# A graph network on one NeuronCore: its middle node stage written out step by step, the three parts of a step on different steps, and the identity added into the skip's weights

## The chip, the cores and the metric

The kernel runs on one core of a Trainium2 chip. The time is the device time of one execution in microseconds (us), as the median of three runs. The five engines are TensorE (PE in the rows; PEld is its weight load), VectorE (DVE), ScalarE (ACT), GpSimd (POOL) and SyncE (SP). They run side by side and meet at semaphores.

## What is computed

Two layers of graph attention over 12,500 nodes and 400,000 edges, each with a residual and a layer norm. The change lies between the two layers, in the part that works on nodes. There, from the sums that the first layer left, come the normalized rows `x1`, and from these the inputs of the second layer:

```python
# end of layer 0: out = segment_sum(weighted) with the softmax's denominator beside it
x = _layernorm(x + out.reshape(N, OUT_C) + bias)
# start of layer 1, for every node
q = (x @ Wq + bq).reshape(n, H, C)      # used as q / sqrt(C)
k = (x @ Wk + bk).reshape(n, H, C)
v = (x @ Wv + bv).reshape(n, H, C)
...
conv = agg.reshape(n, D) + x @ Wskip + bskip
h = _ln(conv + x, g1, b1)               # so conv + x needs x @ Wskip + bskip + x
```

D is 128, H is 8 and C is 16.

## The kernel before

Everything is fp32 but for q, which is stored as three bf16 parts whose sum is q (`PARTS = 3`). Nodes stand in 99 blocks of 128 rows, one row per partition. The kernel is a row of stages, each with its own code on each engine and a barrier behind it: constants, `project0`, `gat_layer` (the edges of layer 0), `middle` (nodes), `edge_layer` (the edges of layer 1) and `finish`.

`middle` takes three blocks at a time (`NBLK = 3`), so it has 33 steps. A step loads `agg` (the sums and, in column C of each head, the denominator) and `xin` (the rows of x), both [128, 3, ...], and stores to `kv_table` and `node1` (skip plus x1, and x1) and `q_table`. On VectorE it computes the denominator's reciprocal, the product with the sums (`att`), adds bias (`attb`) and x (`y`), then statistics and aggregates of the norm. ScalarE takes the square root. VectorE takes its reciprocal and normalizes into the second half of `node`. TensorE turns the three blocks (three transposes to `p_t`, here "the turn"), ScalarE copies them to `x1t`, and TensorE multiplies each block by the 128x512 weights `wcat1` (q, k, v and skip side by side) into one PSUM bank each, `p_w[b]` (here "the product"; the trace shows two matmuls of TensorE per block). VectorE adds the bias and takes the result apart in three pieces per bank: `kv`, `q`, and the first half of `node`. It then adds x1 to the skip (L934) and splits q into its three bf16 parts: cast, subtract, cast, subtract, cast (L392 and L399, helpers).

What sets the order: each engine's instructions run in the order of its own code. VectorE's `step(s, p)` works on two steps: the norm's first part of step s+1, the additions of step s, the normalization of s+1, and the rest of s. TensorE does turn and product of one step in a row. `staggered` and `over_ring` write the first and last steps out and leave the rest to a hardware loop with three steps in its body. Loads are on SP's queue, all three stores on POOL's. `k.wcat1` and `k.bcat1` are scaled for q once, ahead of the first step.

## Time and profile before

| what | value |
|---|---|
| median of three runs | 8898.0 us (8897.6 to 8899.66) |
| the profiled execution | 8899.66 us, of which its span 8898.0 us |
| `middle`, from its first load to the next stage's first instruction | 4137.77 to 4491.06 us of the span |
| mean granted TensorE clock over the span | 0.746 of 2.4 GHz |
| busy over the span | PE 80%, DVE 70%, ACT 45%, POOL 68% |

Spans and busy times come from one profiled execution. The shares over the whole span are means over stages of different kinds; the stage of the change is some 4% of the span, so its own stretch has to be read. In a timeline row stand the start in us from the span's start, the length, the engine, the line, the operation, what it writes and reads, the shape, and in brackets how long the engine had been idle and what ended that. A row with x3 merges three instructions. A "clock" is TensorE's granted clock as a share of 2.4 GHz: 0.50 is 1.2 GHz, 1.00 is 2.4 GHz.

### The profile page before, as it was taken

The page shows a single profiled execution, that of the slowest core. Times are in us where ns is not written, and L with a number is a line of the kernel's source. Part 1 is how long each engine was busy: PE and PEld are TensorE (multiplying, and loading weights), DVE is VectorE, ACT ScalarE, POOL GpSimd, SP SyncE. Part 2 cuts the span into 40 slices and gives each one's busy share as a digit, 9 for nine tenths or more (in the row PEclk, how much of TensorE's full clock was granted, in tenths as well). Part 3 has the DMA queues.
Part 4 walks back from the last instruction along what each step waited for, and adds up shares of the span by engine and source line. Part 5 has one row for each costly group of instructions (what it writes and reads, how often), then busy time and mean ns, then how long its engine had stood idle before and what let it go on. Part 6 is the DMA issues. An engine that isn't in the chain of part 4 may idle for free. (4 is left out here: it accounts for less than half of the span.)

```text
span 8898.0 us, 299165 instructions
## 1 busy us (share of the span) xinstructions
PE 7089.5 (80%) x77340; PEld 5927.0 (67%) x77340; DVE 6271.2 (70%) x22084; ACT 3982.9 (45%) x11797; POOL 6091.7 (68%) x6608
## 2 busy tenths in 40 slices
PE   2666666666677777776679999999999999999966
PEld 2555555555666666664257777888888888888854
DVE  4444444444444444456978888999999999999977
ACT  0322222333333333332045555666666666666644
POOL 1777777777777777774267777777777777777600
PEclk6555555555555555555689999999999999999988
DMA  6333333333333333334455566666666666666622
GB/s 161 77 75 75 76 75 75 76 76 76 76 77 77 77 77 78 78 78 99 145 159 167 171 171 170 173 173 174 175 175 177 177 178 178 177 179 177 169 67 60
DMA packets 1242172, 1101.28 MB, mean 124 GB/s; under 512 B 542070, under 2 KB 1080198, under 8 KB 1241468
## 3 DMA queue, kind: packets, MB, share of 16 engines
q0 software_dynamic: 263024, 684.84, 28.2%
q1 hardware_dynamic: 910334, 391.91, 16.4%
q10 hardware_dynamic: 68750, 23.83, 1.1%
q8 instruction: 22, 0.36, 0.0%
q14 instruction: 42, 0.34, 0.0%
HBM read 916.07 MB, written 183.64 MB: 124 GB/s over the span
## 5 line engine op out<-in xcount | busy, mean ns | idle before, releaser
L587 POOL DMA_INDIRECT g_rows<-table,g_index x3136 | 2975.7, 949 | 1001.8 <-issue 882.9
L587 POOL DMA_INDIRECT e_rows<-kv_table,e_index x3136 | 2972.0, 948 | 957.3 <-issue 923.0
L674 PE MATMUL g_p_sum<-g_wgt,g_hot_f 128*128 128x136 f32 x7040 | 1918.8, 454 | 106.6 <-DVE g_wgt L760 22.5
L674 PEld LDWEIGHTS g_p_sum<-g_wgt,g_hot_f 128*128 128x128 f32 x7040 | 1637.3, 330 | 337.2 <-DVE g_wgt L760 275.3
L647 ACT CAST g_hot_f<-g_hot 128x512 f32<-128x512 bf16 x880 | 543.9, 618 | 2616.1 <-DVE g_hot L638 2613.6
L655 PE MATMUL g_p_hot<-k_ident_b,g_hot 128*128 128x128 bf16 x3520 | 534.9, 307 | 1198.7 <-DVE g_hot L638 1197.9
L655 PEld LDWEIGHTS g_p_hot<-k_ident_b,g_hot 128*128 128x128 bf16 x3520 | 302.7, 130 | 1273.2 <-DVE g_hot L638 1272.3
L735 DVE TENSOR_TENSOR g_score<-g_rows,g_p_tgt 128x32 f32<-128x32 f32 x880 | 163.5, 186 | 1260.8 <-POOLq L81 894.0
L1254 PE MATMUL e_p_sum<-e_wgt,e_hot_f 128*128 128x136 f32 x7040 | 1013.1, 287 | 2.3 <-DVE e_wgt L1184 2.3
L743 DVE SCALAR_TENSOR_TENSOR g_acc<-g_acc,g_unit,g_p_sum 128x136 f32<-128x136 f32 x880 | 312.5, 355 | 851.5 <-PE g_p_sum L674 821.5
L1254 PEld LDWEIGHTS e_p_sum<-e_wgt,e_hot_f 128*128 128x128 f32 x7040 | 881.8, 191 | 2.6 <-issue 2.6
L1158 DVE TENSOR_TENSOR e_ke<-e_rows,e_p_e 128x512 f32<-128x512 f32 x880 | 604.7, 687 | 231.1 <-POOLq L81 182.7
L1326 PE MATMUL e_p_q<-e_qblk,e_hot_t 128*128 128x128 bf16 x10560 | 738.0, 220 | 0.0
L1233 ACT ACTIVATE e_hot_f<-e_p_y,k_ones 128x512 f32<-128x512 f32 x880 | 604.4, 687 | 165.9 <-PE e_p_y L1304 135.6
L1326 PEld LDWEIGHTS e_p_q<-e_qblk,e_hot_t 128*128 128x128 bf16 x10560 | 667.9, 98 | 10.2
L638 DVE TENSOR_SCALAR g_hot<-k_iota_b,g_rel 128x128 bf16<-128x128 bf16 x3520 | 665.7, 263 | 0.1
L1285 PE MATMUL e_p_e<-k_we,e_attr 64*128 64x128 f32 x7040 | 631.0, 297 | 7.6 <-DVE e_ve L1165 3.7
L760 DVE TENSOR_TENSOR g_wgt<-g_rows,g_p_w 128x544 f32<-128x544 f32 x880 | 626.1, 711 | 0.4 <-ACT g_p_w L786 0.4
L1184 DVE TENSOR_TENSOR e_wgt<-e_ve,e_p_sum 128x544 f32<-128x544 f32 x880 | 622.8, 708 | 0.6 <-ACT e_p_sum L1222 0.6
L1285 PEld LDWEIGHTS e_p_e<-k_we,e_attr 64*128 64x128 f32 x7040 | 468.3, 187 | 220.6 <-issue 218.6
L1228 ACT ACTIVATE e_hot_t<-e_p_x,k_ones 128x512 bf16<-128x512 f32 x880 | 603.6, 686 | 15.7 <-PE e_p_x L1278 15.7
L1237 ACT ACTIVATE e_last_hot<-e_p_x,k_ones 128x512 bf16<-128x512 f32 x880 | 598.1, 680 | 0.2 <-PE e_p_x L1311 0.2
(201 smaller groups left out, 14618.1 us busy)
## 6 DMA issues: line engine op xcount, KB each, us to landing
e_attr<-in_attr_t SPq DMA_DIRECT2D x880, 128.0 KB
e_qblk<-q_table SPq DMA_DIRECT2D x880, 96.0 KB
agg<-g_acc SPq DMA_DIRECT2D x880, 68.0 KB
agg<-e_acc SPq DMA_DIRECT2D x880, 68.0 KB
g_rows<-table,g_index POOLq DMA_INDIRECT x3136
e_rows<-kv_table,e_index POOLq DMA_INDIRECT x3136
g_cols<-in_dst_cols SPq DMA_DIRECT2D x880, 2.0 KB
g_tblk<-tgt SPq DMA_DIRECT2D x880, 6.0 KB
```

Source lines behind the costliest of these rows:

```text
L587: nc.gpsimd.indirect_dma_start(out=self.rows[:, (slot + 1) % RING, t, :], out_offset=None, in_=self.table, in_offset=bass.IndirectOffsetOn ...
L638: last = nc.vector.tensor_scalar(u.hot[:, p, t, :], k.iota_b[:, :], u.rel[:, p, t:t + 1], None, ALU.is_equal)
L655: last = nc.tensor.transpose(u.p_hot[:, t, :], u.hot[:, p, t, :], k.ident_b[:, :])
L674: last = nc.tensor.matmul(u.p_sum[p % banks][:, :, :].rearrange("p h c -> p (h c)"), u.hot_f[:, p, t, :], u.wgt[:, p, t, :, :].rearrange(" ...
L760: nc.vector.tensor_tensor(u.wgt[:, p, :, :, :], rows[:, bass.ds(slot, 1), :, 0:AGG].rearrange("p o t (h c) -> p (o t) h c", h=H), p_w[p % ...
L1158: nc.vector.tensor_tensor(ke[:, c, :, :], here[:, :, 0:D], p_e[:, :, :], ALU.add).then_inc(ke_done, 1)
L1184: nc.vector.tensor_tensor(wgt[:, p, :, :, :], ve[:, p % 4, :, :, :], p_w.unsqueeze(3).to_broadcast([P, TILES, H, HC]), ALU.mult).then_inc( ...
L1228: nc.scalar.activation(hot_t[:, n4, :, :], p_x[:, :, :], ACT.Relu, bias=one).then_inc(hot_t_done, 1)
L1233: nc.scalar.activation(hot_f[:, n3, :, :], p_y[:, :, :], ACT.Relu, bias=one).then_inc(hot_f_done, 1)
L1254: nc.tensor.matmul(p_sum, hot_f[:, q, t, :], wgt[:, q, t, :, :].rearrange("p h c -> p (h c)"), start=(t == 0), stop=False)
L1285: last = nc.tensor.matmul(p_e[:, 2 * r + i, 0:D], attr[rows, n4, i, :], k.we[rows, cols], start=True, stop=True)
L1326: last = nc.tensor.matmul(p_q[:, t, :], hot_t[:, n3, t, :], qblk[:, n3, i, :], start=(i == 0), stop=(i == PARTS - 1))
```

## The change

`middle` no longer has loops: a class `Nodes` has a method for each piece of work, and each engine's code calls them for all 33 steps, written out. The pieces of one pass s belong to different steps. VectorE does the front of the norm for s+2 (the bias for s+3), the additions after the product for s, the first subtraction of q's split for s and the second for s-1. TensorE does the product for s+1 and then the turn for s+2. ScalarE takes over q's three casts and the normalization itself (an activation with `rstd` as scale and `shift`, minus mean times `rstd`, as bias), beside the square root and the copy.

The identity is added to the skip's columns of `wcat1` once, so that the product gives the skip plus x1, and the addition of L934 is gone. The result of a bank is no longer taken apart: one addition of 128x512 writes it to `rows`, where q, k, v, skip and x1 stand side by side, and the stores read pieces of it. The product has two sets of three PSUM banks in turn. x is loaded five steps ahead into six buffers, the sums four steps ahead into three. The store of q moves from POOL's queue to SP's.

```diff
+class Nodes:
...
+    def load_x(self, eng, j):
+        if j >= self.xs:
+            eng.wait_ge(self.x1_done, j - self.xs + 1)
+        if j >= NBLK:
+            eng.wait_ge(self.xb_done, j - NBLK + 1)
+            gate(eng, self.sp_passed)
+        eng.dma_start(self.x[:, j % self.xs, :, :], step_rows(self.x_rows, j)).then_inc(self.x_in[j % NBLK], 16)
+
+    def load_sums(self, eng, j):
+        if j >= self.aggs:
+            eng.wait_ge(self.y_done, j - self.aggs + 1)
+            gate(eng, self.sp_passed)
+        eng.dma_start(self.agg[:, j % self.aggs, :, :, :].rearrange("p b h c -> p b (h c)"), step_rows(self.agg0, j)).then_inc(self.agg_in[j % self.aggs], 16)
+
+    def store_rows(self, eng, j):
+        o = j % NBLK
+        eng.wait_ge(self.rows_done, NBLK * (j + 1))
+        gate(eng, self.sp_passed)
+        eng.dma_start(step_rows(self.kv_table, j), self.rows[:, o, :, D:3 * D]).then_inc(self.stored_n[o], 16)
+        eng.dma_start(step_rows(self.node1, j), self.rows[:, o, :, 3 * D:]).then_inc(self.stored_n[o], 16)
+
+    def store_q(self, eng, j):
+        o = j % NBLK
+        eng.wait_ge(self.part_done[PARTS - 1], j + 1)
+        gate(eng, self.sp_passed)
+        eng.dma_start(step_rows(self.q_table, j), self.qparts[:, o, :, :, :].rearrange("p b i c -> p b (i c)")).then_inc(self.stored_q[o], 16)
...
+    def weights(self, dve):
+        nc, k = self.nc, self.k
+        nc.vector.tensor_scalar(k.wcat1[:, 0:D], k.wcat1[:, 0:D], float(C) ** -0.5, None, ALU.mult).then_inc(self.scaled, 1)
+        nc.vector.tensor_scalar(k.bcat1[:, 0:D], k.bcat1[:, 0:D], float(C) ** -0.5, None, ALU.mult).then_inc(self.scaled, 1)
+        nc.vector.tensor_tensor(k.wcat1[:, 3 * D:], k.wcat1[:, 3 * D:], k.ident[:, :], ALU.add).then_inc(self.scaled, 1)
+
+    def add_bias(self, dve, j):
+        x = self.x[:, j % self.xs, :, :]
+        dve.wait_ge(self.x_in[j % NBLK], laps(j, j % NBLK, NBLK, 16))
+        self.nc.vector.tensor_tensor(x, x, self.k.bias0[:, :].unsqueeze(1).to_broadcast([P, NBLK, D]), ALU.add).then_inc(self.xb_done, 1)
+
+    def attention(self, dve, j):
+        att = self.agg[:, j % self.aggs, :, :, 0:C]
+        dve.wait_ge(self.rec_done, j + 1)
+        self.nc.vector.tensor_tensor(att, att, self.rec[:, :, :].unsqueeze(3).to_broadcast([P, NBLK, H, C]), ALU.mult).then_inc(self.att_done, 1)
...
+    def residual(self, dve, j):
+        x = self.x[:, j % self.xs, :, :].rearrange("p b (h c) -> p b h c", h=H)
+        dve.wait_ge(self.att_done, j + 1)
+        dve.wait_ge(self.xb_done, j + 1)
+        self.nc.vector.tensor_tensor(x, self.agg[:, j % self.aggs, :, :, 0:C], x, ALU.add).then_inc(self.y_done, 1)
...
+    def scales(self, dve, j):
+        i = j % 2
+        if j >= 2:
+            dve.wait_ge(self.x1_done, j - 1)
+        dve.wait_ge(self.std_done, j + 1)
+        self.nc.vector.reciprocal(self.rstd[:, i, :], self.std[:, :]).then_inc(self.rstd_done, 1)
+        dve.wait_ge(self.rstd_done, j + 1)
+        self.nc.vector.scalar_tensor_tensor(out=self.shift[:, i, :], in0=self.mv[:, i, :, 0], scalar=-1.0, in1=self.rstd[:, i, :],
+                                            op0=ALU.mult, op1=ALU.mult).then_inc(self.shift_done, 1)
+
+    def finish_rows(self, dve, j, b):
+        o = j % NBLK
+        if b == 0 and j >= NBLK:
+            dve.wait_ge(self.stored_n[o], laps(j - NBLK, o, NBLK, 32))
+        dve.wait_ge(self.w_mm, NBLK * j + b + 1)
+        self.nc.vector.tensor_tensor(self.rows[:, o, b, 0:4 * D], self.p_w[j % self.sets][b][:, :], self.k.bcat1[:, :], ALU.add).then_inc(self.rows_done, 1)
...
+    def subtract(self, dve, j, i):
+        left = self.left[:, j % 2, :, :]
+        value = self.rows[:, j % NBLK, :, 0:D] if i == 0 else left
+        if i == 0 and j >= 2:
+            dve.wait_ge(self.part_done[PARTS - 1], j - 1)
+        dve.wait_ge(self.part_done[i], j + 1)
+        self.nc.vector.tensor_tensor(left, value, self.qparts[:, j % NBLK, :, i, :], ALU.subtract).then_inc(self.left_done[i], 1)
+
+    def deviations(self, act, j):
+        if j > 0:
+            act.wait_ge(self.rstd_done, j)
+        act.wait_ge(self.mv_done, j + 1)
+        self.nc.scalar.activation(self.std[:, :], self.mv[:, j % 2, :, 1], ACT.Sqrt, bias=self.k.eps[:, 0:1]).then_inc(self.std_done, 1)
+
+    def normalize(self, act, j):
+        i, o = j % 2, j % NBLK
+        if j >= NBLK:
+            act.wait_ge(self.stored_n[o], laps(j - NBLK, o, NBLK, 32))
+        act.wait_ge(self.shift_done, j + 1)
+        for b in range(NBLK):
+            last = self.nc.scalar.activation(self.rows[:, o, b, 4 * D:], self.x[:, j % self.xs, b, :], ACT.Identity,
+                                             bias=self.shift[:, i, b:b + 1], scale=self.rstd[:, i, b:b + 1])
+        last.then_inc(self.x1_done, 1)
+
+    def copy_turned(self, act, j):
+        if j >= self.turns:
+            act.wait_ge(self.w_mm, NBLK * (j - self.turns + 1))
+        act.wait_ge(self.t_mm, j + 1)
+        self.nc.scalar.copy(self.x1t[:, j % self.turns, :, :], self.p_t[:, :, :]).then_inc(self.x1t_done, 1)
+
+    def part(self, act, j, i):
+        o = j % NBLK
+        if i == 0:
+            if j >= NBLK:
+                act.wait_ge(self.stored_q[o], laps(j - NBLK, o, NBLK, 16))
+            act.wait_ge(self.rows_done, NBLK * (j + 1))
+            value = self.rows[:, o, :, 0:D]
+        else:
+            act.wait_ge(self.left_done[i - 1], j + 1)
+            value = self.left[:, j % 2, :, :]
+        self.nc.scalar.copy(self.qparts[:, o, :, i, :], value).then_inc(self.part_done[i], 1)
+
+    def turn(self, pe, j):
+        pe.wait_ge(self.x1_done, j + 1)
+        if j > 0:
+            pe.wait_ge(self.x1t_done, j)
+        for b in range(NBLK):
+            last = self.nc.tensor.transpose(self.p_t[:, b, :], self.rows[:, j % NBLK, b, 4 * D:], self.k.ident[:, :])
+        last.then_inc(self.t_mm, 1)
+
+    def product(self, pe, j, b):
+        if b == 0:
+            pe.wait_ge(self.x1t_done, j + 1)
+        if j == 0 and b == 0:
+            pe.wait_ge(self.scaled, 3)
+        if j >= self.sets:
+            pe.wait_ge(self.rows_done, NBLK * (j - self.sets) + b + 1)
+        self.nc.tensor.matmul(self.p_w[j % self.sets][b][:, :], self.x1t[:, j % self.turns, b, :], self.k.wcat1[:, :], start=True, stop=True).then_inc(self.w_mm, 1)
+
 def middle(nc, st, k, a, agg0, kv_table, q_table, node1):
...
+    n = Nodes(nc, st, k, a, agg0, kv_table, q_table, node1, 6, 3, 2, 2)
+    steps = n.steps
+
     with nc.Block() as block:
 
         @block.sync
         def _(sp):
...
+            for s in range(-5, steps + 1):
+                if has(s, 5, steps):
+                    n.load_x(sp, s + 5)
+                if has(s, 4, steps):
+                    n.load_sums(sp, s + 4)
+                if has(s, -1, steps):
+                    n.store_q(sp, s - 1)
+            n.wait_stored(sp)
+
+        @block.gpsimd
+        def _(pool):
+            for s in range(steps):
+                n.store_rows(pool, s)
 
         @block.vector
         def _(dve):
...
+            n.weights(dve)
+            for s in range(-3, steps + 1):
+                if has(s, 2, steps):
+                    n.denominators(dve, s + 2)
+                if has(s, 3, steps):
+                    n.add_bias(dve, s + 3)
+                if has(s, 2, steps):
+                    n.reciprocals(dve, s + 2)
+                if has(s, -1, steps):
+                    n.subtract(dve, s - 1, 1)
+                if has(s, 2, steps):
+                    n.attention(dve, s + 2)
                 if has(s, 0, steps):
...
+                    n.finish_rows(dve, s, 0)
+                if has(s, 2, steps):
+                    n.residual(dve, s + 2)
                 if has(s, 0, steps):
...
+                    n.finish_rows(dve, s, 1)
+                if has(s, 2, steps):
+                    n.statistics(dve, s + 2)
+                if has(s, 0, steps):
+                    n.finish_rows(dve, s, 2)
+                if has(s, 2, steps):
+                    n.moments(dve, s + 2)
+                if has(s, 0, steps):
+                    n.subtract(dve, s, 0)
+                if has(s, 2, steps):
+                    n.scales(dve, s + 2)
+
+        @block.scalar
+        def _(act):
+            for s in range(-2, steps + 1):
+                if has(s, -1, steps):
+                    n.part(act, s - 1, 2)
+                if has(s, 0, steps):
+                    n.part(act, s, 0)
+                if has(s, 2, steps):
+                    n.deviations(act, s + 2)
+                if has(s, 0, steps):
+                    n.part(act, s, 1)
+                if has(s, 2, steps):
+                    n.normalize(act, s + 2)
+                    n.copy_turned(act, s + 2)
 
         @block.tensor
         def _(pe):
...
+            for s in range(-2, steps):
+                if has(s, 1, steps):
+                    for b in range(NBLK):
+                        n.product(pe, s + 1, b)
+                if has(s, 2, steps):
+                    n.turn(pe, s + 2)
```

In the code of before, this is what VectorE has in a row in the loop's body (of a step, from the root's reciprocal to the next step's denominators; `m_split_left` and `m_qparts` are q's remainder and parts):

```order
L846 RECIPROCAL m_ln_rstd<-m_ln_std 128x3 [waits m_ln_std_done]
L849 TENSOR_SCALAR m_node<-m_y,m_ln_mv,m_ln_rstd 128x128 [waits m_ln_rstd_done]
L849 TENSOR_SCALAR m_node<-m_y,m_ln_mv,m_ln_rstd 128x128 x2
L934 TENSOR_TENSOR m_node<-m_node 128x3x128 [waits m_split_done]
L392 CAST m_qparts<-m_q 128x3x128
L399 TENSOR_TENSOR m_split_left<-m_q,m_qparts 128x384 [waits m_split_part0]
L392 CAST m_qparts<-m_split_left 128x3x128 [waits m_split_leftd0]
L399 TENSOR_TENSOR m_split_left<-m_split_left,m_qparts 128x384 [waits m_split_part1]
L392 CAST m_qparts<-m_split_left 128x3x128 [waits m_split_leftd1]
L909 TENSOR_SCALAR m_den<-m_agg 128x24 [waits m_loaded2]
```

And this is most of a step of VectorE in the changed kernel, from attention of step s+2 to the step's end (L987 is the addition after the product, L957 the residual, L995 a subtraction of the split):

```order
L951 TENSOR_TENSOR m_agg<-m_agg,m_rec 128x24x16 [waits m_rec_done]
L987 TENSOR_TENSOR m_rows<-m_p_w,k_bcat 128x512 [waits m_w_mm,m_stored_n0]
L957 TENSOR_TENSOR m_x<-m_agg,m_x 128x384 [waits m_xb_done,m_att_done]
L987 TENSOR_TENSOR m_rows<-m_p_w,k_bcat 128x512 [waits m_w_mm]
L962 BN_STATS m_stats<-m_x 128x6 [waits m_y_done]
L962 BN_STATS m_stats<-m_x 128x6 x2
L987 TENSOR_TENSOR m_rows<-m_p_w,k_bcat 128x512 [waits m_w_mm]
L969 BN_AGGR m_mv<-m_stats 128x2 [waits m_stats_done]
L969 BN_AGGR m_mv<-m_stats 128x2 x2
L995 TENSOR_TENSOR m_left<-m_rows,m_qparts 128x384 [waits m_part0_done,m_part2_done]
L977 RECIPROCAL m_rstd<-m_std 128x3 [waits m_std_done,m_x1_done]
L979 SCALAR_TENSOR_TENSOR m_shift<-m_mv,m_rstd 128x3 [waits m_rstd_done]
```

The additions stand between pieces of the norm of a later step, and the casts are gone from the engine.

On TensorE before, a step's turn and product stand together, and the product waits for VectorE's L934 of the step before (`m_node_done`):

```order
L948 MATMUL m_p_t<-k_ident,m_node 128x128 [waits m_x1t_done,m_x1_done]
L948 MATMUL m_p_t<-k_ident,m_node 128x128 x2
L954 MATMUL m_p_w<-k_wcat,m_x1t 128x512 [waits m_node_done,m_x1t_done]
L954 MATMUL m_p_w<-k_wcat,m_x1t 128x512 x2
L948 MATMUL m_p_t<-k_ident,m_node 128x128 [waits m_x1t_done,m_x1_done]
L948 MATMUL m_p_t<-k_ident,m_node 128x128 x2
```

In the changed kernel the same engine has, at a middle step:

```order
L1040 MATMUL m_p_t<-k_ident,m_rows 128x128 [waits m_x1t_done,m_x1_done]
L1040 MATMUL m_p_t<-k_ident,m_rows 128x128 x2
L1050 MATMUL m_p_w<-k_wcat,m_x1t 128x512 [waits m_rows_done,m_x1t_done]
L1050 MATMUL m_p_w<-k_wcat,m_x1t 128x512 [waits m_rows_done] x2
L1040 MATMUL m_p_t<-k_ident,m_rows 128x128 [waits m_x1t_done,m_x1_done]
L1040 MATMUL m_p_t<-k_ident,m_rows 128x128 x2
```

The order of turns and products among themselves is the same; what moved is the wait: each bank of a product waits for the addition that read the same bank two steps earlier (`m_rows_done`).

ScalarE in the changed kernel, one step (L1031 is a cast of q's split, L1003 the root, L1011 the normalization, L1019 the copy of the turn; before, it had only the root and the copy):

```order
L1031 CAST m_qparts<-m_left 128x3x128 [waits m_left1_done]
L1031 CAST m_qparts<-m_rows 128x3x128 [waits m_rows_done,m_stored_q2]
L1003 ACTIVATE m_std<-m_mv,k_eps 128x3 [waits m_mv_done,m_rstd_done]
L1031 CAST m_qparts<-m_left 128x3x128 [waits m_left0_done]
L1011 ACTIVATE m_rows<-m_x,m_shift,m_rstd 128x128 [waits m_shift_done,m_stored_n1]
L1011 ACTIVATE m_rows<-m_x,m_shift,m_rstd 128x128 x2
L1019 COPY m_x1t<-m_p_t 128x384 [waits m_t_mm,m_w_mm]
```

The first cast of step s stands behind the whole product of s (`m_rows_done`), and the normalization of s+2 behind the second cast of s.

## Rows read from the trace of the kernel before

**Rows 1.** Windows: the middle stage, busy us of each engine, granted clock, DMA share, GB/s.

```profile
4137.80:4490.90 353.10, 203.95 (x297) 76.59 (x297) 311.57 (x992) 26.82 (x67) 74.18 (x99) 0.66 0.44 139
```

**Rows 2.** Waits of VectorE, 4157 to 4478: us in total, times, longest us.

```profile
DVE m_kv L925 <- PE m_p_w L954: 7.1, 25, 0.3
```

**Rows 3.** Timeline, one step, TensorE and ScalarE: start, length, instruction, idle before.

```profile
4276.57 0.90 PE L948 MATMUL m_p_t<-k_ident,m_node 128*128 128x128 f32 x3 [3.34 <-DVE m_node L849]
...
4277.50 0.48 ACT L966 COPY m_x1t<-m_p_t 128x384 f32<-128x384 f32 x1 [4.12 <-PE m_p_t L948]
...
4278.04 5.43 PE L954 MATMUL m_p_w<-k_wcat,m_x1t 128*128 128x512 f32 x6 [0.57 <-ACT m_x1t L966]
...
4286.80 0.90 PE L948 MATMUL m_p_t<-k_ident,m_node 128*128 128x128 f32 x3 [3.34 <-DVE m_node L849]
```

**Rows 4.** Timeline, the step before it, VectorE.

```profile
4269.58 0.18 DVE L909 TENSOR_SCALAR m_den<-m_agg 128x24 f32<-128x24 f32 x1
4269.80 0.30 DVE L911 RECIPROCAL m_rec<-m_den 128x24 f32<-128x24 f32 x1
4270.13 0.56 DVE L913 TENSOR_TENSOR m_att<-m_agg,m_rec 128x384 f32<-128x384 f32 x1
4270.73 0.56 DVE L916 TENSOR_TENSOR m_attb<-m_att,k_bias 128x384 f32<-128x384 f32 x1
...
4275.46 0.16 DVE L846 RECIPROCAL m_ln_rstd<-m_ln_std 128x3 f32<-128x3 f32 x1
4275.65 0.86 DVE L849 TENSOR_SCALAR m_node<-m_y,m_ln_mv,m_ln_rstd 128x128 f32<-128x128 f32 x3
4276.43 0.55 DVE L934 TENSOR_TENSOR m_node<-m_node 128x384 f32<-128x384 f32 x1
4276.90 0.54 DVE L392 CAST m_qparts<-m_q 128x384 bf16<-128x384 f32 x1
```

**Rows 5.** Timeline of VectorE in the edge stage and in the last stage.

```profile
5003.32 0.67 DVE L1170 TENSOR_TENSOR e_prod<-e_ke,e_p_q 128x512 f32<-128x512 f32 x1
...
8652.77 0.62 DVE L1409 BATCH_NORM_STATS2 z_stats<-z_y 128x6 f32<-128x128 f32 x3
8653.54 0.31 DVE L1414 BATCH_NORM_AGGREGATE z_mv<-z_stats 128x2 f32<-128x6 f32 x3 [0.15 <-DVE z_stats L1409]
```

**Rows 6.** Groups by form, ScalarE, whole span: count, busy us, mean ns, idle before.

```profile
L647 ACT CAST g_hot_f<-g_hot 128x512 f32<-128x512 bf16 x880 | 543.9, 618 | 2616.1 <-DVE g_hot L638 2613.6 <-issue 2.5
...
L966 ACT COPY m_x1t<-m_p_t 128x384 f32<-128x384 f32 x33 | 15.8, 478 | 137.2 <-PE m_p_t L948 137.2
L855 ACT ACTIVATE m_ln_std<-m_ln_mv,k_eps 128x3 f32<-128x3 f32 x33 | 9.8, 297 | 170.7 <-DVE m_ln_mv L840 170.7
...
L1532 ACT ACTIVATE z_ht<-z_p_t,z_less_bf 128x384 f32<-128x384 f32 x33 | 19.2, 580 | 158.0 <-PE z_p_t L1504 158.0
```

**Rows 7.** Windows, columns as in rows 1: the stage before, two stretches of a step.

```profile
3800.00:3900.00 100.00, 75.85 (x595) 65.57 (x594) 49.72 (x219) 33.93 (x97) 76.04 (x84) 0.50 0.32 78
...
4280.26:4283.68 3.42, 3.21 (x4) 0.68 (x2) 2.84 (x10) 0.30 (x1) 0.75 (x1) 0.56 0.70 226
4283.68:4287.09 3.41, 0.29 (x2) 0.29 (x3) 3.37 (x14) 0.00 (x0) 0.00 (x0) 0.94 0.31 91
```

**Rows 8.** DMA issues: queue, count, KB each, median us to landing.

```profile
node<-m_node POOLq DMA_DIRECT2D x33, 384.0 KB, 3.5
```

**Rows 9.** Timeline: first load, last store, first instruction of the next stage.

```profile
4137.77 0.42 SPq L892 DMA_DIRECT2D m_agg<-agg  x1
...
4484.05 0.75 POOL L977 DMA_DIRECT2D q_table<-m_qparts  x1 [1.32 <-DVE m_qparts L392]
4491.06 0.34 SPq L568 DMA_DIRECT2D e_src<-in_src_cols  x1
```

**Rows 10.** Windows of the edge stage: straight-line code, then its loop.

```profile
4522.00:4550.00 28.00, 26.15 (x341) 22.42 (x339) 23.52 (x72) 15.40 (x48) 21.27 (x24) 0.87 0.59 172
...
4620.00:4700.00 80.00, 72.86 (x995) 59.78 (x993) 68.14 (x209) 45.71 (x145) 60.77 (x67) 1.00 0.59 167
```

148 lines of the change are left out of this document (50 added, 98 removed).

## The prediction

> **What bounds the kernel now.** First the stretches: the stage that the change touches takes 353.1 us of the span [rows 1]. Nothing outside `middle` is edited, so the change moves that number and little else. In the stage VectorE is busy 311.57 us, TensorE 204, ScalarE 27, POOL 74, and the transfers take 0.44 of the sixteen engines' time. Then the waits of the steady part: VectorE waits for nothing but the product, 7.1 us in 25 waits of at most 0.3 us [rows 2]. Then one step in order of time: the turn (the three transposes) starts at 4276.57 and again at 4286.80, so a step is 10.23 us [rows 3], and 33 of these are most of the stage. VectorE works some 9.9 us of it: it is the bound, and the product is only just behind it, since its 5.43 us and the turn hang between this step's normalization and the next step's additions [rows 3, 4].
>
> How VectorE's instructions follow each other matters as much as how long one is. Where one waits for the one before it, a 128x384 operation of 0.56 us starts the next after 0.60 (4270.13 to 4270.73); where it doesn't, the next starts 0.47 after it (4276.43 to 4276.90) [rows 4].
>
> **The change, part by part.** *Removed from VectorE, per step:* the three casts of the split (0.54 to 0.56 each, now on ScalarE), the addition of the normalized rows to the skip (0.55: the identity is in the weights), two of three additions per PSUM bank (nine become three of 512 columns), and the three normalizing operations (0.86 together, now on ScalarE), for which one small operation on 3 columns comes. *Moved:* the norm is for step s+2, the product for s+1, the additions for s, the end of the split for s-1. So neighbours on VectorE mostly don't depend on each other, and cost 0.47 and not 0.60.
>
> *VectorE's new step* (its pass s is called slot s below), in the order in which it stands: denominators 0.17, bias 0.47, reciprocal 0.21 (0.30 less the same overlap of 0.09), second subtraction 0.47, attention 0.47, first addition 0.60 (a 128x512 operation that reads PSUM takes 0.67, and I let 0.07 overlap), residual 0.47, second addition 0.60, statistics 0.62: 4.08 [rows 4, 5]. Then comes the one place with a dependence: the third addition must end (0.67), ScalarE sees it (0.03, as between the turn and its copy), casts 128x384 (not in the trace; between the copy at 0.478 and the 128x512 cast at 0.618, I take 0.50), and VectorE sees that (0.06, as from the copy to the product), so the first subtraction starts 1.26 after the third addition; the aggregates (0.31) lie inside [rows 3, 5, 6]. Then subtraction 0.47, reciprocal 0.16 and 0.03 until the next sees it, the small operation 0.16 (a guess by the 0.16 of the reciprocal), 0.82 [rows 4]. Sum 4.08 + 1.26 + 0.82 = 6.16. The square root (0.297) lies beside the subtraction: free [rows 6]. From below: if the cast cost no wait, 1.26 becomes 0.60 + 0.31 and the step 5.8. From above: if nothing overlapped, every operation at its full length (0.56 for 0.47, 0.30 for 0.21, 0.67 for 0.60, 0.68 for the statistics) gives 6.9. I take 6.25, near the start-to-start sum, with 0.1 for waits that I don't see.
>
> *TensorE's new step.* In its program the turn of s+2 stands behind the product of s+1, and the product of s+2 needs the copy of that turn, so it can't hide the copy: from turn to product 4278.04 - 4276.57 = 1.47, and the product's six matmuls are 5.43 to the modelled end, about 5.1 to the next issue: 6.6 us at the lower clock [rows 3]. That is above 6.25! Which clock holds decides. In the trace the granted clock is 0.50 (1.2 GHz) while turn and product run, and 0.94 in the next stretch, after one in which TensorE was busy 3.21 of 3.42 us; there it does almost nothing (0.29 us), and the clock is low again when the next turn comes [rows 7]. So the fast stretch is granted and wasted, every step. With a step of 6.3 to 6.6 us TensorE has work in every such stretch, part of it then falls into fast ones, and at 2.4 GHz the loop is about 5.1/2 + 1.1 = 3.7. Any mixture of the two is below 6.25. The results are also asked for late: the product of s+2 starts some 2.7 us after VectorE's slot s ends, and its first bank is wanted one slot and 1.6 us later.
>
> *ScalarE's new step:* three casts 1.5, root 0.30, copy 0.48, three normalizations of 128x128 (not in the trace: the 128x384 activation with a bias is 0.580 and the copy of that size 0.478, so 0.1 above a copy; I take 0.35 each): 3.3 us of 6.25 [rows 6]. It is hidden; were they to double, ScalarE would be at 6.6. The order of the built program shows one table load in the stage, as before.
>
> *Queues.* POOL issues two stores per step and not three; what is behind them is only the next step's stores. The q store is on SP now, behind two loads; behind it stand the loads for s+6 and s+5, which are wanted two steps later, so its wait for the last cast costs nothing. The second store lands 3.5 us after its issue [rows 8]. The transfers' share of 0.44 becomes 0.44 x 353/224 = 0.69 over the stage: no bound, but nearer [rows 1].
>
> *Ends.* Start: loads are issued at 4137.77 as before; the first sums are now the third load, so the first denominators come at about +3.7. Two slots of norm alone, each a chain of dependent work (0.17 + 0.47 + 0.33 + 0.60 + 0.60 + 0.77 + 0.33 for the norm's front, 0.35 for the root, 0.35 behind it: 4.0): 11.7 [rows 4 to 6]. Then slots 0 to 30. End: the last product starts 2.7 after slot 30, takes 5.4, then addition, three casts and two subtractions in a chain (0.7 + 3 x 0.55 + 2 x 0.6): 11.7; from the last q store to the next stage's first instruction 7.0, as before [rows 9]. Together 30.4.
>
> **Sum.** The stage becomes 30.4 + 31 x 6.25 = 224.2 and not 353.2 (4137.77 to 4491.06, less 0.1): the span 8898.0 - 353.2 + 224.2 = 8769.0. In general it is 8575.2 + 31 P, with P the step. The profiled execution took 8899.66, 1.7 above its span, and the median is 8898.0, equal to the span; so the median goes to **8769**.
>
> **Rivals.**
> 1. *TensorE becomes the bound* (P = 6.6: 8780). It holds if the clock stays low. For it: in the stage before, TensorE was busy 75.85 of 100 us and the clock stayed at 0.50. Against: 0.94 after the busiest stretch [rows 7]. The Trainium skill, TensorE: Matmul & The Clock Gate, "A second HAM failure mode: psum-queue depth-cycling", says that cycling through PSUM banks each iteration lets TensorE idle briefly so often that its clock swings between the levels. Two sets of banks are such cycling; by that page the loop would stay near 8780 at worst, since swinging still gives some fast stretches. No run here shows it yet. Its section "HAM oscillation — how this bites in real kernels" adds that double buffering in PSUM gave one kernel no further gain; taken so, only the lighter VectorE would count, which is 6.25 again.
> 2. *VectorE's operations don't overlap* or waits add up, P about 6.9: 8790. For it: 14 of 18 instructions of a step wait on a semaphore, where 15 of 30 did. Against: the addition to the skip waits too, for work long done, and overlaps the one behind it [rows 4].
> 3. *Less than the sum*, P about 5.8: 8755, if the cast's wait is filled.
> 4. *Slower than before: instructions don't arrive.* The loop over 33 steps is gone, and each of VectorE's, ScalarE's and TensorE's instructions is fetched once, in straight-line code. If each step lost 10.41 - 6.25 = 4.2 us to it, the time would be back at 8898; beyond, it is slower. Against: the edge stage begins in straight-line code, and there VectorE is busy 23.52 of 28 us (0.84), in its loop 68.14 of 80 (0.85) [rows 10]. I see no such price.
> 5. *Stores hold back the ring of three rows:* from the third addition through both stores (0.75 + 3.5), normalization, turn, product and addition is 4.3 + 8.6 = 12.9 us and has three steps, 18.8 us [rows 3, 8]. It binds only when the stores take over 10.2 us, and reaches 8898 at 22.6. A mild case of it, stores of 12 us, costs as much as rival 2.
>
> **How the numbers follow.** VectorE bound with P 6.05 to 6.5 (8763 to 8777): 0.60. TensorE bound, 8780: 0.17. Rival 2 or mild 5, 8785 to 8800: 0.13. Rival 3, 8750 to 8762: 0.07. Rival 4 or a hard 5: 0.03, of which 0.02 beyond 8916. The range 8757 to 8793 leaves out about half of rival 3's and of rival 2's weight and all of 4. A measurement of this kernel tells about 0.2% (18 us) from no change. Faster 0.97, same 0.01, slower 0.02.
>
> **What would show it.** The stage about 224 us long; turns 6.2 to 6.3 us apart, VectorE over 90% busy in it; its only idle time before the first subtraction, ended by the cast, about 0.35 us; products of 2.7 us beside ones of 5.4; no wait of VectorE for the product outside the ends. Wrong if turns are 6.6 apart at clock 0.50 throughout with VectorE waiting for the product (rival 1), if idle time ended by "issue" or by DMA appears on VectorE (4, 5), or if the edge stage's length moves by more than a few us.

## The result and the profile after

| | before | after |
|---|---|---|
| median of four runs each | 8897.8 us (8894.39 to 8899.66) | 8755.06 us (8752.04 to 8757.46) |
| the profiled execution and its span | 8899.66, 8898.0 us | 8757.46, 8755.8 us |
| `middle`, first load to next stage's first instruction | 353.3 us | 214.0 us |

The ratio is 0.984, with a 95% interval of 0.982 to 0.986. The kernel is 142.7 us faster; 129 us were forecast. Sign and size are right, and yet 8755.06 lies 1.9 us below the range's lower end of 8757: the range was too high and, on its fast side, too narrow.

The stage in windows of the kernel after, with the columns of [rows 1]: the whole stage, its steady part, and two stretches of it.

```profile
4135.80:4349.80 214.00, 140.73 (x297) 55.70 (x297) 184.41 (x597) 110.05 (x265) 49.33 (x66) 0.80 0.73 230
4168.50:4174.00 5.50, 5.47 (x7) 2.22 (x8) 4.98 (x18) 2.78 (x7) 1.49 (x2) 0.50 0.80 245
4162.50:4165.50 3.00, 2.84 (x6) 1.06 (x6) 2.57 (x10) 1.12 (x4) 0.53 (x1) 1.00 0.53 157
4160.00:4330.00 170.00, 121.72 (x252) 47.81 (x252) 155.55 (x508) 93.06 (x228) 42.35 (x57) 0.82 0.77 242
```

Against [rows 1], VectorE's work fell from 311.57 to 184.41 us and ScalarE's rose from 26.82 to 110.05. In the steady part VectorE is busy 155.55 of 170 us (0.915). The transfers' share went from 0.44 to 0.73, with the same data in less time. TensorE's clock swings: a product takes 2.84 us where it is 1.00 and 5.49 where it is 0.50. Its mean over the stage is 0.80, where it was 0.66 before.

Waits of VectorE in the stage after (what waited, on what; us in total, times, longest us), beside [rows 2]:

```profile
DVE m_left L995 <- ACT m_qparts L1031: 17.7, 36, 0.9
...
DVE m_rows L987 <- PE m_p_w L1050: 0.3, 1, 0.3
```

The wait for the product has gone (7.1 us in 25 waits before, one of 0.3 now), and one for ScalarE's cast has come. No wait in the stage is put down to "issue", and the only ones for a DMA are those for the first loads (1.9 and 1.2 us). One step of VectorE in the timeline after, from first subtraction to first subtraction:

```profile
4231.40 0.56 DVE L995 TENSOR_TENSOR m_left<-m_rows,m_qparts 128x384 f32<-128x384 f32 x1 [0.48 <-ACT m_qparts L1031]
4231.87 0.17 DVE L977 RECIPROCAL m_rstd<-m_std 128x3 f32<-128x3 f32 x1
4232.07 0.16 DVE L979 SCALAR_TENSOR_TENSOR m_shift<-m_mv,m_rstd 128x3 f32<-128x3 f32 x1
4232.15 0.17 DVE L942 TENSOR_SCALAR m_den<-m_agg 128x24 f32<-128x24 f32 x1
4232.24 0.55 DVE L938 TENSOR_TENSOR m_x<-m_x,k_bias 128x384 f32<-128x384 f32 x1
4232.71 0.30 DVE L946 RECIPROCAL m_rec<-m_den 128x24 f32<-128x24 f32 x1
4232.92 0.50 DVE L995 TENSOR_TENSOR m_left<-m_left,m_qparts 128x384 f32<-128x384 f32 x1
4233.33 0.55 DVE L951 TENSOR_TENSOR m_agg<-m_agg,m_rec 128x384 f32<-128x384 f32 x1
4233.80 0.69 DVE L987 TENSOR_TENSOR m_rows<-m_p_w,k_bcat 128x512 f32<-128x512 f32 x1
4234.40 0.55 DVE L957 TENSOR_TENSOR m_x<-m_agg,m_x 128x384 f32<-128x384 f32 x1
4234.86 0.69 DVE L987 TENSOR_TENSOR m_rows<-m_p_w,k_bcat 128x512 f32<-128x512 f32 x1
4235.46 0.67 DVE L962 BATCH_NORM_STATS2 m_stats<-m_x 128x6 f32<-128x128 f32 x3
4236.05 0.67 DVE L987 TENSOR_TENSOR m_rows<-m_p_w,k_bcat 128x512 f32<-128x512 f32 x1
4236.64 0.31 DVE L969 BATCH_NORM_AGGREGATE m_mv<-m_stats 128x2 f32<-128x6 f32 x3
4237.43 0.56 DVE L995 TENSOR_TENSOR m_left<-m_rows,m_qparts 128x384 f32<-128x384 f32 x1 [0.48 <-ACT m_qparts L1031]
```

The step is 4237.43 - 4231.40 = 6.03 us. A price is read here as the distance from one start to the next. Two short operations show what that means: `m_shift` takes 0.16 us and `m_den` 0.17, but 0.08 and 0.09 us after each has started, the next one starts. The one idle time is 0.48 us ahead of the first subtraction. ScalarE's cast for it begins 0.76 after the third addition has started (4236.05):

```profile
4236.81 0.51 ACT L1031 CAST m_qparts<-m_rows 128x384 bf16<-128x384 f32 x1 [1.29 <-DVE m_rows L987]
```

It ends at 4237.32, and VectorE goes on 0.11 later: 0.76 + 0.51 + 0.11 = 1.38 from addition to subtraction. ScalarE's two new forms in groups by form of the stage (count, busy us, mean ns, idle before):

```profile
L1011 ACT ACTIVATE m_rows<-m_x,m_shift,m_rstd 128x128 f32<-128x128 f32 x99 | 41.6, 482 | 1.0 <-DVE m_shift L979 0.9
L1031 ACT CAST m_qparts<-m_left 128x384 bf16<-128x384 f32 x66 | 33.9, 513 | 17.9 <-DVE m_left L995 17.9
```

Last, the stage's ends in the timeline after, answering to [rows 9]: the first load, the last product, the next stage's first instruction.

```profile
4135.80 0.95 SPq L901 DMA_DIRECT2D m_x<-in_x_rows  x2
...
4337.10 2.84 PE L1050 MATMUL m_p_w<-k_wcat,m_x1t 128*128 128x512 f32 x6 [0.62 <-ACT m_x1t L1019]
...
4349.82 0.35 SPq L568 DMA_DIRECT2D e_src<-in_src_cols  x1
```

### The profile page after: what moved, and what is told of

It is laid out like the page before. It is cut to its first block and busy times, and to the rows that moved or that the text cites. A ratio compares the mean times of both kernels' runs of the same rounds, so it can differ in the third digit from the quotient of the medians.

```text
span 8755.8 us, 298745 instructions
## 1 busy us (share of the span) xinstructions
PE 7021.4 (80%) x77340; PEld 5900.8 (67%) x77340; DVE 6142.1 (70%) x21689; ACT 4060.2 (46%) x11995; POOL 6068.5 (69%) x6575
## 5 line engine op out<-in xcount | busy, mean ns | idle before, releaser
L1319 DVE TENSOR_TENSOR e_prod<-e_ke,e_p_q 128x512 f32<-128x512 f32 x880 | 599.3, 681 | 0.0
```

## The experiments

Code outside `middle` is the same in all of them, and yet what it took moved from profile to profile: the stage began 4134.7 to 4141.5 us into the span (4150.2 once), and what comes after the stage took 4402.7 to 4410.5 us. A total of one run can therefore mislead by several us. The stage's own length doesn't: the kernel after gave 214.0 and, again, 214.2. So the experiments are judged by that length. The times of e1, e8 and e0 are medians of 4, 5 and 5 runs, the others are one run each, and every stage length comes from one profile. "Mean step" is the mean over 32 steps between the first and the last of VectorE's reciprocals `m_rstd`, filling steps among them; the kernel before has 10.16 by it, the kernel after 5.95.

| experiment | time, us | stage, us | against after | mean step, us |
|---|---|---|---|---|
| e1 wait filled | 8756.4 | 206.5 | -7.5 | 5.66 |
| e2 one set of banks | 8761.09 | 214.5 | +0.5 | 5.95 |
| e3 skip's addition in the wait | 8764.33 | 214.3 | +0.3 | 5.95 |
| e4 skip's addition after it | 8772.08 | 228.9 | +14.9 | 6.40 |
| e5 grouped by piece | 8780.48 | 232.4 | +18.4 | 6.49 |
| e6 bias on GpSimd | 8788.37 | 239.6 | +25.6 | 6.74 |
| e7 product twice | 8779.57 | 232.8 | +18.8 | 6.40 |
| e8 filled and reordered | 8737.11 | 198.5 | -15.5 | 5.47 |
| e0 the kernel after, again | 8758.97 | 214.2 | +0.2 | 5.95 |
| e9 casts on VectorE | 8792.95 | 243.5 | +29.5 | 6.82 |
| e10 norm on VectorE | 8781.84 | 237.5 | +23.5 | 6.64 |
| e11 q store on GpSimd | 8776.43 | 216.3 | +2.3 | 5.97 |

**e1, the wait filled.** Denominators and bias move from the head of VectorE's slot to behind the aggregates, ahead of the first subtraction.

```diff
-                if has(s, 2, steps):
-                    n.denominators(dve, s + 2)
-                if has(s, 3, steps):
-                    n.add_bias(dve, s + 3)
...
                     n.moments(dve, s + 2)
+                if has(s, 3, steps):
+                    n.denominators(dve, s + 3)
+                if has(s, 4, steps):
+                    n.add_bias(dve, s + 4)
```

> Denominators and bias of the next slot stand between the aggregates and the first subtraction, where VectorE waits 0.48 us for the cast in every step of the changed kernel. Theory A (the step is the sum of VectorE's start-to-start times plus that wait): the two, 0.09 + 0.47, lie in the wait, the first subtraction still starts 1.38 us after the third addition, and the step goes from 6.03 to 5.47 us, 31 times: some 17 us less than the changed kernel, about 8738. Theory B (the step is a loop of normalization, turn, copy and product through ScalarE and TensorE): no change, 8755, with the wait found elsewhere on VectorE.

The stage is 7.5 us shorter. VectorE in the timeline of e1, from the third addition to the second subtraction:

```profile
4232.60 0.67 DVE L987 TENSOR_TENSOR m_rows<-m_p_w,k_bcat 128x512 f32<-128x512 f32 x1
4233.19 0.30 DVE L969 BATCH_NORM_AGGREGATE m_mv<-m_stats 128x2 f32<-128x6 f32 x3
4233.41 0.14 DVE L942 TENSOR_SCALAR m_den<-m_agg 128x24 f32<-128x24 f32 x1
4233.47 0.55 DVE L938 TENSOR_TENSOR m_x<-m_x,k_bias 128x384 f32<-128x384 f32 x1
4233.98 0.56 DVE L995 TENSOR_TENSOR m_left<-m_rows,m_qparts 128x384 f32<-128x384 f32 x1
...
4234.73 0.30 DVE L946 RECIPROCAL m_rec<-m_den 128x24 f32<-128x24 f32 x1
4235.11 0.56 DVE L995 TENSOR_TENSOR m_left<-m_left,m_qparts 128x384 f32<-128x384 f32 x1
```

From third addition to first subtraction it is 1.38 us as before, and now two operations worth 0.56 in the old step lie inside. But the step fell by 0.32 (6.03 to 5.71), not by 0.56. The second subtraction now stands 1.13 behind the first instead of 1.52, and ScalarE's cast between the two hasn't moved against the first: in e1 it is

```profile
4234.57 0.51 ACT L1031 CAST m_qparts<-m_left 128x384 bf16<-128x384 f32 x1 [0.49 <-DVE m_left L995]
```

and ends at 4235.08, 0.03 before the subtraction starts at 4235.11. It still begins 0.59 after the first subtraction, as in the kernel after. The reciprocal ahead of it costs 0.38 and not 0.21, and the subtraction 0.48 and not 0.41. A stall was filled, and 0.24 of the 0.56 went to the next link of the same chain. Theory A's 5.47 us a step was missed by that much. The shorter stage doesn't show in the total of 8756.4. In the profiled run (8756.73) the stage began 5.7 us later than in the kernel after; for the other three runs no stage length is known.

**e2, one set of PSUM banks.**

```diff
-    n = Nodes(nc, st, k, a, agg0, kv_table, q_table, node1, 6, 3, 2, 2)
+    n = Nodes(nc, st, k, a, agg0, kv_table, q_table, node1, 6, 3, 2, 1)
```

> One set of three PSUM banks in place of two, nothing else. Theory A: the product of step s+1 now waits for the additions of step s and begins later in the slot, but its results are wanted a slot later: the step stays 6.03 us, 8755 within 3. Theory B: the loop through TensorE gets longer by the wait for the additions, the step goes to 7 us or more, 8785 or more.

214.5 us against 214.0 and 214.2: the second set is worth nothing here. TensorE does wait more for VectorE's additions (its weight loads 19.3 us in 38 waits between 4160 and 4320, and 4.9 in 11 in the kernel after), but VectorE waits as before, 0.48 a step at the first subtraction and not for the product.

**e3, the addition to the skip back on VectorE, inside the wait,** with the identity taken out of the weights; **e4, the same addition behind the wait.** In both, the store of `node1` also waits for it. The call, the last two lines below, stands ahead of `subtract(s, 0)` in e3 and behind `scales(s + 2)` in e4.

```diff
-        nc.vector.tensor_tensor(k.wcat1[:, 3 * D:], k.wcat1[:, 3 * D:], k.ident[:, :], ALU.add).then_inc(self.scaled, 1)
...
+    def add_x1(self, dve, j):
+        rows = self.rows[:, j % NBLK, :, :]
+        dve.wait_ge(self.rows_done, NBLK * (j + 1))
+        self.nc.vector.tensor_tensor(rows[:, :, 3 * D:4 * D], rows[:, :, 3 * D:4 * D], rows[:, :, 4 * D:], ALU.add).then_inc(self.node_done, 1)
...
+                if has(s, 0, steps):
+                    n.add_x1(dve, s)
```

> The identity is taken out of the weights and the addition of the normalized rows to the skip put back on VectorE, once per step, between the aggregates and the first subtraction. Theory A: 0.47 us of work inside a wait of 0.48, so the step stays 6.03 to 6.1 us, 8755 to 8758. Rival (every instruction on VectorE costs its length): 0.55 x 31 = 17 us more, 8772.

> The same addition, but behind the two small operations at the end of the slot, outside the wait. Theory A: 0.47 x 31 = 15 us more than the changed kernel, about 8770; this is what the identity in the weights is worth where no wait covers it. Theory B: no change.

The same operation costs 0.3 us of the stage in the one place and 14.9 in the other. In e3 it is in the 0.48 of idle time: the first subtraction still starts 1.38 behind the third addition (4233.96 and 4235.34 in its timeline), and the step is still 6.03. In e4 it stands in the open, where VectorE's timeline shows what it adds:

```profile
4235.18 0.55 DVE L994 TENSOR_TENSOR m_rows<-m_rows 128x384 f32<-128x384 f32 x1
4235.65 0.17 DVE L944 TENSOR_SCALAR m_den<-m_agg 128x24 f32<-128x24 f32 x1
```

That is 4235.65 - 4235.18 = 0.47 from start to start, and 31 x 0.47 = 14.6. The identity in the weights has no worth by itself in this schedule: it saves an operation for which there was room. Behind the wait it would be worth 15 us.

**e5, each piece's operations together,** in the order denominators, reciprocal, attention, residual, statistics; bias; second subtraction; the three additions; aggregates, first subtraction, scales.

> The same instructions on VectorE in another order: denominators, reciprocal, attention, residual and statistics of step s+2 in a row, each dependent on the one before, then bias, second subtraction and the three additions. Theory C (part of the gain is that neighbours no longer depend on each other): four pairs cost about 0.13 us more each, the step goes from 6.03 to 6.55 us, 16 us more than the changed kernel, 8771. Rival (only what VectorE executes counts, not the order): 8755.

The same instructions and the same wait of 0.48, and 18.4 us more (some 16 were expected). VectorE in e5:

```profile
4231.41 0.30 DVE L946 RECIPROCAL m_rec<-m_den 128x24 f32<-128x24 f32 x1
4231.75 0.56 DVE L951 TENSOR_TENSOR m_agg<-m_agg,m_rec 128x384 f32<-128x384 f32 x1
4232.35 0.56 DVE L957 TENSOR_TENSOR m_x<-m_agg,m_x 128x384 f32<-128x384 f32 x1
4232.94 0.68 DVE L962 BATCH_NORM_STATS2 m_stats<-m_x 128x6 f32<-128x128 f32 x3
```

Where each needs the one before it, reciprocal, attention and residual cost 0.34, 0.60 and 0.59; in the kernel after, 0.21, 0.47 and 0.46. These three are 0.39 of the 0.54 us a step that the interleaving is worth.

**e6, the bias on GpSimd,** ahead of its stores.

```diff
-        self.nc.vector.tensor_tensor(x, x, self.k.bias0[:, :].unsqueeze(1).to_broadcast([P, NBLK, D]), ALU.add).then_inc(self.xb_done, 1)
+        self.nc.gpsimd.tensor_tensor(x, x, self.k.bias0[:, :].unsqueeze(1).to_broadcast([P, NBLK, D]), ALU.add).then_inc(self.xb_done, 1)
...
-            for s in range(steps):
-                n.store_rows(pool, s)
+            for s in range(-3, steps):
+                if has(s, 3, steps):
+                    n.add_bias(pool, s + 3)
+                if has(s, 0, steps):
+                    n.store_rows(pool, s)
...
-                if has(s, 3, steps):
-                    n.add_bias(dve, s + 3)
```

> The bias is added to x on GpSimd, ahead of its two stores, and not on VectorE. Theory A: VectorE's step loses 0.47 us, 31 times, 8740. Rival: GpSimd's addition and VectorE's operations get in each other's way, or GpSimd's own step (1.5 us of stores and an addition of unknown length) delays stores; then 8750 or more, and VectorE's operations are longer.

An operation of 0.47 left VectorE and the stage grew by 25.6 us. VectorE in the timeline of e6:

```profile
4233.45 0.75 DVE L979 SCALAR_TENSOR_TENSOR m_shift<-m_mv,m_rstd 128x3 f32<-128x3 f32 x1
4234.12 0.17 DVE L942 TENSOR_SCALAR m_den<-m_agg 128x24 f32<-128x24 f32 x1
4234.32 0.30 DVE L946 RECIPROCAL m_rec<-m_den 128x24 f32<-128x24 f32 x1
4234.54 1.09 DVE L995 TENSOR_TENSOR m_left<-m_left,m_qparts 128x384 f32<-128x384 f32 x1
```

and GpSimd beside it:

```profile
4233.41 0.77 POOL L914 DMA_DIRECT2D node<-m_rows  x1
4234.20 1.00 POOL L938 TENSOR_TENSOR m_x<-m_x,k_bias 128x384 f32<-128x384 f32 x1
```

The second subtraction takes 1.09 where it took 0.50, and ends 0.43 after the addition (4235.20). The denominators and the reciprocal, which lie beside the addition too, keep their 0.17 and 0.30: they read one tile of SBUF each, and the subtraction reads two. The Trainium skill, SBUF — State Buffer, "Who interferes with whom", says just this: a VectorE instruction with two SBUF inputs contends with a GpSimd instruction that reads SBUF, and one with a single input doesn't, outside the modes that use both ports. For the subtraction this trace agrees, with 0.59 us.

`m_shift` takes 0.75 where it took 0.16, and it too reads two tiles, but its record ends just as the addition's begins (4234.20). It lies beside the issue of the `node` store, and beside the same issue in the kernel after (4232.02 to 4232.77) it kept its 0.16. So the addition behind the store has to do with it, but how it holds `m_shift` up ahead of its own record isn't shown; spans on GpSimd are rough. Together the two cost VectorE 1.2 us a step from start to start, and the step went from 6.03 to 6.88.

**e7, every matmul of the product issued twice,** the second over the first, so that only TensorE's work doubles.

```diff
+        self.nc.tensor.matmul(self.p_w[j % self.sets][b][:, :], self.x1t[:, j % self.turns, b, :], self.k.wcat1[:, :], start=True, stop=True)
         self.nc.tensor.matmul(self.p_w[j % self.sets][b][:, :], self.x1t[:, j % self.turns, b, :], self.k.wcat1[:, :], start=True, stop=True).then_inc(self.w_mm, 1)
```

> Each matmul of the product is issued twice into the same bank, so TensorE has 12 per step. In the changed kernel six take 2.84 us at a granted clock of 1.00 and 5.49 at 0.50. If TensorE's clock rises and stays up under this load, its loop is about 5.1 + 1.15 = 6.3 us and the step about 6.3: 8763. If the clock stays at 0.50: 10.2 + 1.5 = 11.7 us per step, 8930. If it swings as now, between these, some 7 to 8 us per step and 8785 to 8820. Theory A holds only as long as TensorE's loop is below VectorE's 6.03, so in each case VectorE must now wait for the product.

The window of e7's steady part, columns as above:

```profile
4160.00:4330.00 170.00, 153.52 (x401) 69.12 (x400) 147.16 (x479) 84.36 (x212) 40.23 (x54) 1.00 0.75 230
```

Under twice the load the granted clock rose from 0.82 to 1.00 throughout. The steady step is 6.37 us, set now by the round that the prediction described (product, turn, copy). It was expected that VectorE would then wait for the product. In the steady part it does so once, for 0.3 us; instead its wait at the first subtraction grew to 0.82. The way there leads through ScalarE's order:

```profile
4235.28 0.48 ACT L1019 COPY m_x1t<-m_p_t 128x384 f32<-128x384 f32 x1 [2.69 <-PE m_p_t L1040]
4235.66 0.51 ACT L1031 CAST m_qparts<-m_left 128x384 bf16<-128x384 f32 x1
4236.07 0.51 ACT L1031 CAST m_qparts<-m_rows 128x384 bf16<-128x384 f32 x1
4236.69 0.56 DVE L995 TENSOR_TENSOR m_left<-m_rows,m_qparts 128x384 f32<-128x384 f32 x1 [0.82 <-ACT m_qparts L1031]
```

TensorE's turn comes late behind the doubled product, ScalarE waits 2.69 for it ahead of the copy, and the casts stand behind the copy in ScalarE's program. So TensorE with twice the product at the upper clock is bound at 6.37; with the product once, VectorE waited for it once, 0.3 us. The stage's 18.8 us are 14.5 in its steps (32 x 0.453) and the rest in its ends.

**e8, the wait filled and the rest reordered:** e1, and the second subtraction two places later, behind the first addition and attention (the cut is against e1).

```diff
                     n.reciprocals(dve, s + 2)
-                if has(s, -1, steps):
-                    n.subtract(dve, s - 1, 1)
-                if has(s, 2, steps):
-                    n.attention(dve, s + 2)
                 if has(s, 0, steps):
...
+                    n.attention(dve, s + 2)
+                if has(s, -1, steps):
+                    n.subtract(dve, s - 1, 1)
+                if has(s, 2, steps):
                     n.residual(dve, s + 2)
```

> As e1_fill, with the second subtraction later in the slot (reciprocal, first addition, attention, second subtraction, residual, second addition), since e1 was 5.71 us per step and not 5.47: there the wait was gone at the first subtraction, but the second one then stood too close to its cast (0.38 us behind the reciprocal and not 0.21). Theory A: the step is 5.5 us, the stage 9 to 10 us shorter than the changed kernel's 214.0 by e1's 7.4 and another 6, thus about 200, and the time some 13 us below the changed kernel's. If the step stays at 5.7, something else than the cast's distance held e1.

8737.11 us (8735.67 to 8739.32), where the kernel after had 8758.97 and the kernel before 8902.25 on the same chip: 0.981 of before (0.980 to 0.983), against 0.984 (0.983 to 0.985). It beats both. In its timeline VectorE waits for nothing in a steady step:

```profile
4230.76 0.56 DVE L995 TENSOR_TENSOR m_left<-m_rows,m_qparts 128x384 f32<-128x384 f32 x1
...
4231.51 0.30 DVE L946 RECIPROCAL m_rec<-m_den 128x24 f32<-128x24 f32 x1
4231.73 0.63 DVE L987 TENSOR_TENSOR m_rows<-m_p_w,k_bcat 128x512 f32<-128x512 f32 x1
4232.27 0.55 DVE L951 TENSOR_TENSOR m_agg<-m_agg,m_rec 128x384 f32<-128x384 f32 x1
4232.73 0.55 DVE L995 TENSOR_TENSOR m_left<-m_left,m_qparts 128x384 f32<-128x384 f32 x1
...
4236.23 0.56 DVE L995 TENSOR_TENSOR m_left<-m_rows,m_qparts 128x384 f32<-128x384 f32 x1
```

A step is 4236.23 - 4230.76 = 5.47, 0.56 less than after: exactly the denominators (0.09) and the bias (0.47). The reciprocal costs 0.22 again, because the subtraction behind it in e1 no longer asks for the cast too early. With all of the 0.48 of idle time filled, the rest of the 0.56 (0.08) lay beside the aggregates, from which the next operation now starts after 0.22, not after their 0.31. That a later second subtraction alone gave back what e1 had lost shows that the second cast was the cause. The stage is 198.5 us, where about 200 were expected.

**e0, the kernel after again,** on the chip of e8.

> The changed kernel, unedited, on the same chip as the others, for the comparison of totals: stage 214.0 us, step 6.03, whatever the stages before it take on this chip.

Its stage is 214.2 us. The mean clock in its steady part (4162 to 4332) is 0.87, where the first profile had 0.82, and the stage's length is the same within 0.2 us. Its runs spread from 8753.87 to 8764.38; by the profiles, it is the rest of the program that varies.

**e9, the casts back on VectorE:** the first behind the aggregates, the other two in the next pass, behind the bias and behind the first addition, and the first subtraction behind the scales; **e10, the normalization back on VectorE,** three operations for the small one.

```diff
-        self.nc.scalar.copy(self.qparts[:, o, :, i, :], value).then_inc(self.part_done[i], 1)
+        self.nc.vector.tensor_copy(self.qparts[:, o, :, i, :], value).then_inc(self.part_done[i], 1)
...
```

```diff
-        self.nc.vector.scalar_tensor_tensor(out=self.shift[:, i, :], in0=self.mv[:, i, :, 0], scalar=-1.0, in1=self.rstd[:, i, :],
-                                            op0=ALU.mult, op1=ALU.mult).then_inc(self.shift_done, 1)
+        for b in range(NBLK):
+            last = self.nc.vector.tensor_scalar(self.rows[:, o, b, 4 * D:], self.x[:, j % self.xs, b, :], self.mv[:, i, b, 0:1],
+                                                self.rstd[:, i, b:b + 1], ALU.subtract, ALU.mult)
+        last.then_inc(self.x1_done, 1)
...
-                    n.normalize(act, s + 2)
```

> The three casts of q's split back on VectorE, each with other work between it and its neighbours in the chain. Theory A: three casts at 0.47 start to start, less the wait of 0.48 for ScalarE that is then gone: 6.03 + 1.41 - 0.48 + 0.1 for one dependent pair = 7.0 us per step, stage about 245. If offloading gained nothing but its own wait (rival: VectorE idles as long as it would have worked), 214.

> The three normalizing operations back on VectorE in place of the small operation on three columns. Theory A: 0.78 start to start (three took that in the kernel of before) less 0.08: 6.73 us per step, stage 214 + 22 = 236. Theory B (a loop through ScalarE, where three normalizations take 1.26 us, sets the step): the loop gets shorter and the stage does not grow.

The casts on ScalarE are worth 29.5 us, although they bring the idle time of 0.48 (in e9 it is gone, and 0.18 a step for the root has come; 243.5 us, about 245 expected); the normalization there is worth 23.5 us, although it takes ScalarE 1.26 us a step and VectorE a small operation more (237.5 us, 236 expected).

**e11, the store of q back on GpSimd's queue,** ahead of the step's other two.

```diff
-                if has(s, -1, steps):
-                    n.store_q(sp, s - 1)
...
-            for s in range(steps):
-                n.store_rows(pool, s)
+            for s in range(steps + 1):
+                if has(s, -1, steps):
+                    n.store_q(pool, s - 1)
+                if has(s, 0, steps):
+                    n.store_rows(pool, s)
```

> The store of q is issued by GpSimd's queue, as before the change, ahead of the two stores of the next step, and no longer by SP's. Theory A (a queue with slack on either side): the step stays at 6.03 us and the stage at 214, within 2; only the stage's end may move by the longer issue, 0.75 against 0.35 us. Rival: SP's loads had waited behind the q store, or GpSimd's third store delays the ring of rows: the stage moves by 6 us or more, and a wait of VectorE or ScalarE for a DMA appears.

The stage is 216.3 us, 2.3 more, with a steady step of 6.03 as after: the queue on which the store stands hardly matters. Of the 2.3 us, 1.4 lie behind the last full step. The 8776.43 us come from elsewhere, since the same code ahead of the stage took some 14 us longer in this run (it began at 4150.2).

## Why the prediction was right in direction, and its range too high

The span was to be 8575.2 + 31 P. Its parts, forecast and measured:

| | forecast | measured | difference, us |
|---|---|---|---|
| 31 steps | 31 x 6.25 | 31 x 6.02 | -7.2 |
| from the last full slot to the next stage | 18.7 | 15.4 | -3.3 |
| from the first load to slot 0 | 11.7 | 12.1 | +0.4 |
| start of the stage | 4137.77 | 4135.80 | -2.0 |
| what comes after it | 4406.9 | 4406.0 | -1.0 |

Together -13.1, and the span is 8755.8 where 8769.0 was forecast. The last two lines are the variation of unchanged code, as the experiments' profiles have it. The median lies 0.7 us below the profiled span, where the forecast took the two as equal. With the first three lines alone the time would have been 8758.9, inside the range: the 1.9 us by which it was left are less than the 3.7 that unchanged code and this last step gave. The same kernel measured again (e0) has its median at 8758.97, inside the range. So that the range was left at all is a matter of chance; that its middle was 10 us too high is the sum's own fault.

**What failed: the step of 6.25.** It is 6.03, operation by operation as in the timeline shown. The sum of starts, 6.16, was off in five places: denominators 0.09 for 0.17 and the small operation 0.08 for 0.16, both priced at their length although the next starts on their heels; second subtraction 0.41 for 0.47; statistics 0.59 for 0.62; against them, the passage from third addition to first subtraction 1.38 for 1.26. That makes 0.13 with the 0.01s of rounding. The other 0.09 are the "0.1 for waits that I don't see": there were none. The prediction counted the one place at which VectorE waits, found 1.26 for it, and then paid for waits a second time. e4 is the check on the method: an independent 128x384 operation that stands uncovered costs 0.47 there too, as [rows 4] had it.

**The passage.** Addition 0.76 to the cast (0.70 forecast), cast 0.51 (0.50), 0.11 to the subtraction (0.06). The mechanism is right, and the idle time is 0.48 where 0.35 was announced.

**The end.** The last product was priced at the lower clock, 5.4 us; it ran at the upper one in 2.84 (4337.10). That is 2.6 of the 3.3 us. [rows 7] had shown that the clock is 0.94 after a busy stretch, and the prediction used that for the steps, but not for the end.

**The range's lower end.** 8757 was a cut through rival 3, which the prediction placed at 8755 as "the cast's wait is filled". The wait wasn't filled (0.48 us a step), yet the time came out there: the likeliest case itself was 10 us too high: 2.8 by the margin without a row (31 x 0.09), 4.0 by the five places of the sum (31 x 0.13, short operations most), 3.3 by the end, most of it the clock of one product. The time reached rival 3's by another way than the one that rival 3 names. Where it was filled (e8), the step went to 5.47, below the 5.8 that rival 3 allowed as a floor.

**What was right.** VectorE is the bound (0.915 busy), with neighbours that don't depend on each other at 0.47; e5 makes that worth 18.4 us, e9 and e10 give 29.5 and 23.5 to the work moved. What larger additions are worth wasn't tested alone. In the trace before, the nine of a step go from 4273.27 (the first, below) to 4275.46 (the reciprocal behind them in [rows 4]), 2.19 us, and three at 0.60 are 1.80:

```profile
4273.27 0.42 DVE L925 TENSOR_TENSOR m_kv<-m_p_w,k_bcat 128x256 f32<-128x256 f32 x1 [0.21 <-PE m_p_w L954]
```

That makes an estimated 12 us of the stage (31 x 0.39). The normalization on ScalarE takes 0.482 by its record and not 0.35 (three in a row 1.26 and not 1.05), ScalarE is busy 93.06 of 170 us, and both are hidden, as said. The stage's transfers came to 0.73 (0.69 forecast).

**The rivals.** *TensorE bound:* a product at 0.50 takes 5.49 and the next turn begins right at its end, but products at 1.00 come between, and VectorE waited for a product once, 0.3 us. At a mean clock of 0.82 and of 0.87 (e0) the stage is as long. The Trainium skill, TensorE: Matmul & The Clock Gate, "A second HAM failure mode: psum-queue depth-cycling", lays such a swing to TensorE's short idle times as it cycles through PSUM banks, and says that it costs throughput. This case shows the swing, but no cost in time: with one set of banks (e2) the mean clock is 0.83 and the stage 214.5 us, and with the product doubled (e7) the clock stays at 1.00. The Trainium skill, on the same page, "HAM oscillation — how this bites in real kernels", says that double buffering in PSUM gave one kernel no further gain. That agrees with e2: 214.5 against 214.0 us. *No overlap:* excluded by the timeline's starts. *Instruction fetch:* no wait by "issue" on VectorE in the stage; a version of the stage in loops wasn't tried, so what straight-line code costs is bounded by that and by a sum that closes without it. *Stores hold the ring:* the node store lands 3.8 us after its issue (3.5 before, [rows 8]) and nothing waits for it; e11, with a third store on the queue, changes the stage by 2.3 us.
